# An attention and FFN layer on one core: maxima, scores and side pieces in one pool of seven PSUM banks, and the second norm's root on GpSimd

## The chip, the cores and the metric

The kernel runs on one NeuronCore of a Trainium2 chip. The metric is the device time of one execution in microseconds (us), as the median of several runs. The engines are TensorE (PE in the rows, PEld for its weight loads), VectorE (DVE), ScalarE (ACT), GpSimd (POOL) and SyncE (SP, which issues most DMAs).

## What is computed

One transformer layer with conditioning, for x of shape (2, 1024, 256), 16 heads of 16 features and an FFN width of 1024, all in float32:

```python
xn = modulate(layernorm(x), shift_a, scale_a)
q, k, v = (xn @ wq + bq), (xn @ wk + bk), (xn @ wv + bv)     # 16 heads each
attn = softmax(q @ k.T / sqrt(16)) ; x = x + (attn @ v) @ wo + bo
xn = modulate(layernorm(x), shift_f, scale_f)                # the second norm
x = x + gelu(xn @ w1 + b1) @ w2 + b2
```

shift and scale come from `cond @ wt + bt`. A layernorm divides by sqrt(var + 1e-5).

## The kernel before

**Stages.** A head stage loads x and the weights, normalises the first tokens and makes the first transposes ("T"), the first Q and K blocks and some of V (L612 to L615). Then comes the attention, written as a software pipeline over 128 steps (16 pairs of heads times 8 chunks of 128 keys); the loop index s runs from -13 to 127 (L619 to L641). Then a tail: the rest of the output projection, the second norm of the second half of the tokens, and the FFN (L643).

**One step s of the attention.** For the step 13 ahead, PE computes four tiles of raw scores (L578, `score_max`), each 128 queries by 512 keys, whose row maxima VectorE takes (L845, `tile_max`). For the step 2 ahead it computes four tiles of scores again, now with the maximum subtracted in the product (L590, `score_exp`), and ScalarE writes their exponentials to SBUF (L697). For step s itself it multiplies the exponentials with V into one accumulating bank (L607, `weigh_values`, "PV": 8 records for 4 matmuls). The order on PE is fixed: maximum tile 0 and score tile 0 (below: couple 0), couple 1, PV, couple 2, couple 3, and then the side work of the step. The two matmuls of a couple lie on different halves of the array's rows. Couples 0 and 1 stand ahead of PV, 2 and 3 behind it.

**Side work** is everything else that has to be done meanwhile, cut into pieces that are spread over steps (L173 to L197): "Q" and "K" pieces of later head blocks (L485), "V" (L496), "T" (transposes of normalised x, L475), "turn" (a transpose of the maxima, L503, once per pair), "out" (four transposes of a finished pair, L509, once per pair, at steps 8, 16, 24 and so on), "A" and "O" (the output projection, L516 and L527), "N" (transposes of the second norm's result, L535, at steps 91 to 94) and "H" (the FFN's first product, L569). In the tail come "Y" (the second product, also L569) and "Z" (transposes of the result, L563).

**PSUM.** There are 8 banks of 128 x 512 floats. Banks 4, 5 and 6 are a ring for the maximum tiles: tile t waits until VectorE has read tile t - 3 (L576, L577). Bank 7 is PV's. Banks 0 to 3 hold score tiles and side pieces. Which of them a tile takes is settled when the program is written, by `plan()` (L220 to L253): it walks the PE's order and gives each item the bank whose last holder was read earliest, counted in reads. `bank_free` (L261) turns the last holder into a semaphore wait that PE makes ahead of the item.

**The second norm.** VectorE adds the O pieces to x and takes means and variances of the first 8 token tiles in steps 76 to 86 (`moments2`, `variance2`, L883 and L887). At step 87 ScalarE takes the square roots (L660, `deviation2`), at step 88 VectorE the reciprocals (L899, `reciprocal2`), then GpSimd normalises 8 tiles (L313) for the N pieces. For the other 8 tiles the same happens in the tail, with the normalising on VectorE (L942): ScalarE takes the root after the eighth Gelu of the first 512 tokens. ScalarE holds the tables of one set of functions at a time; where the next function is of another set the trace has an ACT_TABLE_LOAD.

**The tail on VectorE.** For each 512 tokens it splits eight hidden tiles into a high and a low part (L923, L925); after the fourth of them it reads the Z pieces of the 512 tokens before (L946 to L948, L880).

Of the kernel before, what the change touches and what calls it, by code (L numbers as in the profile page):

```python
# [11 lines left out]
P = 128  # L12
EPS = 1e-5
# [9 lines left out]
def layer_program(nc, x, cond, ln1_w, ln1_b, ln2_w, ln2_b, wq, bq, wk, bk, wv, bv, wo, bo,  # L23
# [22 lines left out]
    SCORE_ORDER = (1, 0, 3, 2)  # L46
    SCALE = float(HD) ** -0.5
# [5 lines left out]
    with ExitStack() as ctx:  # L53
# [38 lines left out]
        rstd = sb("rstd", [P, NT], F32)  # L92
        neg_half = sb("neg_half", [P, 2, 2, 2 * TB], F32)
# [4 lines left out]
        with ExitStack() as first_use:  # L98
# [25 lines left out]
        MAX_BANK, MAX_BANKS, PV_BANK = 4, 3, 7  # L124
# [25 lines left out]
            sem("stats2_step"), sem("var2_ready"), sem("std2_ready"), sem("rstd2_ready"))  # L150
        xhat2_ready = sem("xhat2_ready")
# [41 lines left out]
        DEV2_STEP = 87  # L193
# [22 lines left out]

        def reader(item):
            return "hidden" if item[0] == "H" else "vector" if item[0] in ON_VECTOR else "scalar"

        def plan():  # L220
            used = {n: (n, None) for n in range(4)}
            clock = 8

            def visit(piece):
                nonlocal clock
                item, i = piece[:-1], piece[-1]
                if i == 0:
                    n = min(used, key=lambda m: used[m][0])
                    bank[item], before[item] = n, used[n][1]
                    used[n] = (10 ** 6, item)  # L230
                if i == PIECES.get(item[0], 1) - 1:

                    used[bank[item]] = (clock + (40 if item in early_hidden else 0), item)
                    clock += 1
                    place[item] = len(order[reader(item)]) + 1
                    order[reader(item)].append(item)

            for piece in head_work:
                visit(piece)
            for s in range(-LEAD, STEPS):  # L240
                if s + LEAD == STEPS - 1:
                    for t in range(4 * STEPS - MAX_BANKS, 4 * STEPS):
                        used[MAX_BANK + t % MAX_BANKS] = (clock, ("max", t))
                        clock += 1
                if 0 <= s + AHEAD < STEPS:
                    for j in SCORE_ORDER:
                        visit(("E", s + AHEAD, j, 0))
                for piece in side_work[s]:
                    visit(piece)
            used[PV_BANK] = (clock, ("pv", PAIRS - 1))  # L250
            clock += 1
            for piece in tail_work:
                visit(piece)  # L253
# [7 lines left out]
        def bank_free(item):  # L261
# [4 lines left out]
            if last[0] == "max":  # L266
                return [(smax_read, last[1] + 1)]
# [105 lines left out]
        def _(pool):  # L373
# [33 lines left out]

            def split_weight(i, high, low, w):
# [11 lines left out]
            split_block(3)  # L420
            pool.wait_ge(rstd2_ready, 1)
# [4 lines left out]
            for tg in range(TG):  # L426
                for c in range(DC):
                    split(("N", tg, c))

        @block.tensor  # L430
        def _(pe):
# [187 lines left out]
            for s in range(-LEAD, STEPS):  # L619
# [8 lines left out]
                for side in range(2):  # L628
                    for h in range(2):
                        if maxima:  # L630
                            score_max(unit, side, h)
                        if scores:
                            score_exp(step, SCORE_ORDER[2 * side + h])
                    if side == 0 and s >= 0:
                        weigh_values(s)

                    if side == 0 and not scores and s < 0:
                        for piece in side_work[s][:1]:
                            side_piece(*piece)
                for piece in side_work[s][0 if scores or s >= 0 else 1:]:  # L640
                    side_piece(*piece)  # L641
# [5 lines left out]
        def _(act):  # L647
# [76 lines left out]
            for s in range(-LEAD, STEPS):  # L724
# [16 lines left out]
                if s == DEV2_STEP:  # L741
                    deviation2(0)
# [9 lines left out]
            deviation2(1)  # L752
# [12 lines left out]
        def _(dve):  # L765
# [75 lines left out]
            def tile_max(unit, side, h):  # L841
                p, qc = divmod(unit, TB)
                tile = 4 * unit + 2 * side + h
                dve.wait_ge(smax_psum, tile + 1)
                nc.vector.tensor_reduce(neg_half[:, p % 2, side, TB * h + qc:TB * h + qc + 1],  # L845
                                        psum[:, MAX_BANK + tile % MAX_BANKS, :], axis=AX_X, op=ALU.max,
# [50 lines left out]
            def reciprocal2(b):  # L897
                dve.wait_ge(std2_ready, b + 1)
                nc.vector.reciprocal(rstd[:, b * TB:(b + 1) * TB], std[:, b * TB:(b + 1) * TB]).then_inc(rstd2_ready, 1)  # L899
                dve.wait_ge(rstd2_ready, b + 1)  # L900

            for s in range(-LEAD, STEPS):
                unit = s + LEAD
                if unit < STEPS:
                    for side in range(2):
                        for h in range(2):
                            tile_max(unit, side, h)
# [9 lines left out]
                if s == DEV2_STEP + 1:  # L917
# [55 lines left out]
```

## Time and profile before

| what | value |
|---|---|
| median of 3 runs | 551.42 us (549.7 to 556.72) |
| the profiled execution's own time | 551.14 us |
| its span, first to last instruction | 549.3 us |
| mean granted TensorE clock | 0.973 |
| busy: PE / DVE / ACT / POOL | 94% / 75% / 63% / 14% of the span |

The span is 1.8 us shorter than the time of the same execution. A busy share is an average over stages with different limits, and a PE that is busy is not at its peak, since the ends of matmuls are modelled. All times below are in us from the start of the span.

### The profile page before, as it was taken

Reading aid. Unit: us, or ns where it says so; the run is one execution under the profiler, and the core shown is the slowest. Engines: PE = TensorE matmul, PEld = TensorE weight load, DVE = VectorE, ACT = ScalarE, POOL = GpSimd, SP = SyncE. Lnnn points to the kernel's source line nnn. Section 1 sums busy time; section 2 is a strip of 40 time slices with the busy share of each in tenths; the row PEclk is TensorE's granted clock in tenths of the full one; section 3 lists DMA queues with packets and bytes.
Section 4 is the critical chain, followed back from the end, with each engine's and each line's share of the span. In section 5 each row is a group of like instructions: output and inputs, shape, how many; then the busy total and the mean of one; then the engine's idle time right before and its main releaser. Section 6 shows DMA issues by size and latency. Waiting matters only on the chain.

```text
span 549.3 us, 7830 instructions
## 1 busy us (share of the span) xinstructions
PE 514.9 (94%) x2876; PEld 239.8 (44%) x2876; DVE 410.0 (75%) x772; ACT 344.7 (63%) x630; POOL 79.4 (14%) x77
## 2 busy tenths in 40 slices
PE   7879999989999999999999998999999999999996
PEld 3453543333333333333333442333333458888885
DVE  6546889999998789999878998899994038354270
ACT  1421357787777788778677768788787882524240
POOL 1401970000001250000121000840000000500000
PEclk9877989999999999999999999999999999999999
DMA  8088300404304042240404223140000000010011
GB/s 283 5 128 164 120 2 1 58 2 58 50 12 58 2 58 27 33 58 6 55 1 59 28 32 45 15 58 2 1 2 1 1 1 1 1 38 11 29 40 38
DMA packets 12094, 21.76 MB, mean 40 GB/s; under 512 B 2164, under 2 KB 8728, under 8 KB 11544
## 3 DMA queue, kind: packets, MB, share of 16 engines
q1 hardware_dynamic: 11120, 19.82, 21.2%
q10 hardware_dynamic: 936, 1.44, 1.1%
q8 instruction: 23, 0.38, 0.3%
q14 instruction: 15, 0.12, 0.1%
HBM read 6.44 MB, written 2.10 MB: 16 GB/s over the span
## 4 chain that ended last, share of the span: by engine, by line
PE 72%; DVE 21%; ACT 3%; issue 2%; DMA 1%; SPq 0%; DVEq 0%; ACTq 0%
PE psum L607 18%; PE psum L578 18%; DVE neg_half L845 17%; PE psum L569 16%; PE psum L485 7%; PE psum L590 4%; PE psum L527 3%; PE psum L496 2%; ACT probs L697 1%; DMA stack<-parts 1%; PE psum L509 1%; PE psum L516 1%; PE psum L535 1%; DVE attn L870 1%; PE psum L437 1%
## 5 line engine op out<-in xcount | busy, mean ns | idle before, releaser
L845 DVE TENSOR_REDUCE neg_half<-psum 128x1 f32<-128x512 f32 x512 | 322.0, 683 | 44.1 <-PE psum L578 43.6
L697 ACT ACTIVATE probs<-psum 128x512 f32<-128x512 f32 x512 | 269.6, 602 | 77.1 <-PE psum L590 77.0
L578 PE MATMUL psum<-stack 48*128 48x512 f32 x512 | 192.3, 464 | 20.2 <-DVE neg_half L845 14.9
L590 PE MATMUL psum<-stack 49*128 49x512 f32 x512 | 189.7, 458 | 0.3 <-DVE neg_half L845 0.3
L578 PEld LDWEIGHTS psum<-stack 48*128 48x128 f32 x512 | 82.0, 187 | 188.7 <-DVE neg_half L845 156.4
L607 PE MATMUL psum<-probs,v_sb 128*17 128x512 f32 x1024 | 136.2, 604 | 0.3 <-ACT probs L697 0.2
L590 PEld LDWEIGHTS psum<-stack 49*128 49x128 f32 x512 | 80.4, 185 | 12.7 <-ACT probs L697 10.3
L569 PE MATMUL psum<-xn_of,w_high 128*128 128x512 f32 x128 | 41.3, 403 | 0.0
L923 DVE CAST stack<-hid_full 128x512 fp32r<-128x512 f32 x32 | 13.7, 429 | 35.4 <-ACT hid_full L705 35.3
L569 PE MATMUL psum<-stack,w_high 128*128 128x512 f32 x128 | 39.6, 390 | 0.0
L391 POOL CAST parts<-full 128x512 fp32r<-128x512 f32 x12 | 7.4, 613 | 222.7 <-ACT full L675 189.5
L705 ACT ACTIVATE hid_full<-psum,cols 128x512 f32<-128x512 f32 x32 | 21.7, 691 | 26.8 <-PE psum L569 26.8
L607 PEld LDWEIGHTS psum<-probs,v_sb 128*17 128x17 f32 x1024 | 17.0, 95 | 38.1 <-ACT probs L697 25.0
L569 PEld LDWEIGHTS psum<-stack,w_high 128*128 128x128 f32 x128 | 24.0, 188 | 5.1
L569 PEld LDWEIGHTS psum<-xn_of,w_high 128*128 128x128 f32 x128 | 23.4, 188 | 5.5 <-issue 0.5
L867 DVE RECIPROCAL rsum<-psum 128x16 f32<-128x16 f32 x16 | 4.0, 250 | 28.8 <-PE psum L509 28.8
L569 PE MATMUL psum<-xn_of,w_low 128*128 128x512 f32 x64 | 25.2, 394 | 0.0
L569 PE MATMUL psum<-stack,w_low 128*128 128x512 f32 x64 | 24.9, 389 | 0.0
L675 ACT ACTIVATE full<-psum,cols 128x512 f32<-128x512 f32 x16 | 11.0, 688 | 21.8 <-PE psum L485 21.6
L485 PE MATMUL psum<-xn_t,wq_sb 128*128 128x512 f32 x32 | 20.9, 751 | 4.0 <-ACT xn_t L669 4.0
L925 DVE TENSOR_TENSOR stack<-hid_full,stack 128x512 fp32r<-128x512 f32 x32 | 23.2, 724 | 1.1
L692 ACT ACTIVATE mlp_out_t<-psum,cols 128x512 f32<-128x512 f32 x8 | 5.4, 687 | 28.6 <-PE psum L569 28.6
(80 smaller groups left out, 357.1 us busy)
## 6 DMA issues: line engine op xcount, KB each, us to landing
stack<-parts SPq DMA_DIRECT2D x93, 128.0 KB, 4.3
w_sb<-in_L_cond_w SPq DMA_DIRECT2D x2, 1024.0 KB, 7.5
out_dram<-x_sb SPq DMA_DIRECT2D x8, 256.0 KB, 2.3
x_sb<-in_x SPq DMA_DIRECT2D x3, 512.0 KB, 6.9
x_sb<-in_x ACTq DMA_DIRECT2D x1, 512.0 KB, 3.5
attn<-in_L_cond_wt_attn ACTq DMA_DIRECT2D x1, 512.0 KB, 6.1
attn<-in_L_cond_wt_ffn SPq DMA_DIRECT2D x1, 512.0 KB, 7.8
stack<-neg_max_t SPq DMA_DIRECT2D x32, 4.0 KB
```

The source lines that it names most:

```text
L485: mm = nc.tensor.matmul(to, (wq_sb if kind == "Q" else wk_sb)[:, piece, c * P:(c + 1) * P], xn_t[:, piece, tokens], start=(piece == 0), st ...
L527: last = nc.tensor.matmul(to[:, piece * D:(piece + 1) * D], attn_t[:, tg % 2, k, at:at + P], wo_sb[:, k, :], start=(k == 0), stop=(k == DC ...
L569: mm = nc.tensor.matmul(to, w[a], act[b], start=first and i == 0, stop=last and i == 2)
L578: nc.tensor.matmul(psum[:, MAX_BANK + tile % MAX_BANKS, :], stack_side(p, h, KS, 0)[:, qc * P:(qc + 1) * P], stack_side(p, h, KS, 1)[:, si ...
L590: nc.tensor.matmul(psum[:, bank["E", step, j], :], stack_side(p, h, KS + 1, 1)[:, kc * P:(kc + 1) * P], queries[:, half, :, :], start=True ...
L607: last = nc.tensor.matmul(psum[32 * j:32 * j + VW, PV_BANK, :], v_sb[:, b, kc, c * (H // DC) + head + j % 2, :], probs[:, step % PROBS, j, :],
L675: nc.scalar.activation(full[:, n % FULLS, :], src, ACT.Identity, bias=cols[:, col:col + 1]).then_inc(act_done, 1)
L697: nc.scalar.activation(probs[:, step % PROBS, j, :], psum[:, bank["E", step, j], :], ACT.Exp, scale=SCALE).then_inc(act_done, 1)
L705: nc.scalar.activation(hid_full[:, n % 4, :], psum[:, bank["H", tg, f], :], ACT.Gelu, bias=cols[:, B1 + f:B1 + f + 1]).then_inc(hid_full_r ...
L845: nc.vector.tensor_reduce(neg_half[:, p % 2, side, TB * h + qc:TB * h + qc + 1], psum[:, MAX_BANK + tile % MAX_BANKS, :], axis=AX_X, op=AL ...
L923: nc.vector.tensor_copy(hid_high[:, f, :], hid_full[:, n % 4, :]).then_inc(hid_high_ready, 1)
L925: nc.vector.tensor_tensor(hid_low[:, f, :], hid_full[:, n % 4, :], hid_high[:, f, :], ALU.subtract).then_inc(hid_ready, 1)
```

## The change

One pool of seven banks (0 to 6) now serves maximum tiles, score tiles and side pieces; PV keeps bank 7. `plan()` gets a clock per engine instead of a count of reads: an assumed cost for each item on PE (0.13 for a tile of a couple, 1.0 for PV, 0.9 for a Q, K, V or O piece, 1.4 for H), an assumed read time (0.6 for a maximum tile, 0.48 for a score tile), and reads in order on ScalarE and VectorE. The read of a Z piece is assumed to start as soon as VectorE's earlier reads of PSUM are done; the splits of hidden tiles are not in that clock. Each item takes the bank that this clock frees first, and waits for the read of that bank's last holder, be it a maximum tile, a score tile or a piece. The order of the work on PE stays what it was: the new `sequence(s)` yields the same list as the old loops (PV behind couple 1, side work at the end of the step), and the M_ORDER of the maxima is 0, 1, 2, 3 as before.

The second norm's root leaves ScalarE and VectorE: `deviation2` and `reciprocal2` go, and GpSimd adds EPS and raises to the power -0.5 (`root2`), ahead of its own normalising for the first 8 tiles, and between the splits of the N pieces of the first and the second half for the others; VectorE then waits for it in the tail.

```diff
@@ plan
-            used = {n: (n, None) for n in range(4)}
-            clock = 8
...
+            free, last = {n: 0.0 for n in range(7)}, {n: None for n in range(7)}
+            clock = {"pe": 0.0, "scalar": 0.0, "vector": 0.0, "hidden": 0.0}
+
+            def visit(piece, cost):
                 item, i = piece[:-1], piece[-1]
                 if i == 0:
-                    n = min(used, key=lambda m: used[m][0])
-                    bank[item], before[item] = n, used[n][1]
-                    used[n] = (10 ** 6, item)
+                    n = min(free, key=lambda m: free[m])
+                    clock["pe"] = max(clock["pe"], min(free[n], HELD))
+                    bank[item], before[item] = n, last[n]
+                    free[n], last[n] = HELD, item
+                clock["pe"] += cost
                 if i == PIECES.get(item[0], 1) - 1:
...
+                    start = max(clock["pe"] + FILL, clock[who])
+                    clock[who] = start + (0.0 if who == "hidden" else READ.get(item[0], 0.6))
+                    free[bank[item]] = start + READ.get(item[0], 0.6) + BACK
+                    if item in early_hidden:
+                        free[bank[item]] += 50.0
@@ bank_free
-            if last[0] == "max":
-                return [(smax_read, last[1] + 1)]
+            if last[0] == "M":
+                _, unit, side, h = last
+                return [(smax_read, 4 * unit + M_ORDER.index(2 * side + h) + 1)]
@@ gpsimd
+            def root2(b):
+                tiles = slice(b * TB, (b + 1) * TB)
+                pool.wait_ge(var2_ready, TB * (b + 1))
+                nc.gpsimd.tensor_scalar(std[:, tiles], mean_var[:, tiles, 1], EPS, None, ALU.add).then_inc(std2_ready, 1)
+                pool.wait_ge(std2_ready, b + 1)
+                pool.wait_ge(minus_half_made, 1)
+                nc.gpsimd.tensor_tensor(rstd[:, tiles], std[:, tiles], minus_half[:, :], ALU.pow).then_inc(rstd2_ready, 1)
...
             split_block(3)
+            nc.gpsimd.memset(minus_half[:, :], -0.5).then_inc(minus_half_made, 1)
+            root2(0)
             pool.wait_ge(rstd2_ready, 1)
             for t in range(TB):
                 normalise2(nc.gpsimd, t)
             pool.wait_ge(w_split, 2)
             for tg in range(TG):
+                if tg == 2:
+                    root2(1)
                 for c in range(DC):
                     split(("N", tg, c))
@@ tensor, score_max
-                tile = 4 * unit + 2 * side + h
-                if tile >= MAX_BANKS:
-                    pe.wait_ge(smax_read, tile - MAX_BANKS + 1)
-                nc.tensor.matmul(psum[:, MAX_BANK + tile % MAX_BANKS, :],
+                for free in bank_free(("M", unit, side, h)):
+                    pe.wait_ge(*free)
+                nc.tensor.matmul(psum[:, bank["M", unit, side, h], :],
@@ scalar
-            def deviation2(b):
-                act.wait_ge(var2_ready, TB * (b + 1))
-                nc.scalar.activation(std[:, b * TB:(b + 1) * TB], mean_var[:, b * TB:(b + 1) * TB, 1],
-                                     ACT.Sqrt, bias=eps_col[:, 0:1]).then_inc(std2_ready, 1)
...
-                if s == DEV2_STEP:
-                    deviation2(0)
...
-            deviation2(1)
@@ vector
-            def reciprocal2(b):
-                dve.wait_ge(std2_ready, b + 1)
-                nc.vector.reciprocal(rstd[:, b * TB:(b + 1) * TB], std[:, b * TB:(b + 1) * TB]).then_inc(rstd2_ready, 1)
-                dve.wait_ge(rstd2_ready, b + 1)
...
-                if s == DEV2_STEP + 1:
-                    reciprocal2(0)
...
-            reciprocal2(1)
+            dve.wait_ge(rstd2_ready, 2)
             for t in range(TB, NT):
                 normalise2(nc.vector, t)
```

## Rows read from the trace of the kernel before

**Rows 1.** The waits: who waited for whom, us in total, times, longest.
```profile
PEld psum L578 <- DVE neg_half L845: 156.4, 235, 1.7
DVE neg_half L845 <- PE psum L578: 43.6, 114, 5.3
```

**Rows 2.** Timeline of a plain step: start, us, engine, line, operation, [idle before <-releaser].
```profile
209.94 0.50 PE L578 MATMUL psum<-stack 48*128 48x512 f32 x1
210.48 0.69 DVE L845 TENSOR_REDUCE neg_half<-psum 128x1 f32<-128x512 f32 x1 [0.20 <-PE psum L578]
210.51 0.60 ACT L697 ACTIVATE probs<-psum 128x512 f32<-128x512 f32 x1 [0.62 <-PE psum L590]
...
211.22 0.50 PE L578 MATMUL psum<-stack 48*128 48x512 f32 x1 [0.31 <-DVE neg_half L845]
...
211.66 0.62 PE L607 MATMUL psum<-probs,v_sb 128*17 128x512 f32 x4
...
212.64 0.50 PE L578 MATMUL psum<-stack 48*128 48x512 f32 x1
```

**Rows 3.** Timeline of the next step: four reads in a row on each reader.
```profile
213.18 2.49 DVE L845 TENSOR_REDUCE neg_half<-psum 128x1 f32<-128x512 f32 x4 [0.21 <-PE psum L578]
213.21 2.06 ACT L697 ACTIVATE probs<-psum 128x512 f32<-128x512 f32 x4 [0.63 <-PE psum L590]
```

**Rows 4.** Timeline of a late step, without maxima: the last score tile ahead of PV.
```profile
437.75 0.50 PE L590 MATMUL psum<-stack 49*128 49x512 f32 x1
438.18 0.62 PE L607 MATMUL psum<-probs,v_sb 128*17 128x512 f32 x4
```

**Rows 5.** Timeline of PE in a step with a Q piece, couple 2 to couple 2.
```profile
182.65 0.50 PE L578 MATMUL psum<-stack 48*128 48x512 f32 x1
...
183.32 1.12 PE L485 MATMUL psum<-xn_t,wq_sb 128*128 128x512 f32 x2
...
186.03 0.50 PE L578 MATMUL psum<-stack 48*128 48x512 f32 x1
```

**Rows 6.** Timeline of PE: PV of steps 17 and 18, behind an out piece's step.
```profile
126.94 0.62 PE L607 MATMUL psum<-probs,v_sb 128*17 128x512 f32 x4
...
129.75 0.62 PE L607 MATMUL psum<-probs,v_sb 128*17 128x512 f32 x4
```

**Rows 7.** The chain that ended last, 336 to 348: start, us, what.
```profile
336.15 1.03 PE psum L607 x8
...
338.80 1.28 ACT L660
...
340.41 1.28 ACT L697
...
344.62 1.57 PE psum L607 x8
...
347.90 0.98 PE psum L607 x8
```

**Rows 8.** Timeline of VectorE and GpSimd: the eighth variance, and the normalising behind the root.
```profile
336.12 0.17 DVE L889 BATCH_NORM_AGGREGATE mean_var<-bn 128x2 f32<-128x6 f32 x1
...
344.44 9.67 POOL L313 TENSOR_SCALAR xn_t<-x_sb,mean_var,rstd 128x256 f32<-128x256 f32 x8 [54.12 <-DVE rstd L899]
```

**Rows 9.** Timeline of VectorE and PE in the tail: variances, normalising, N pieces.
```profile
461.29 0.36 DVE L889 BATCH_NORM_AGGREGATE mean_var<-bn 128x2 f32<-128x6 f32 x4
...
466.04 2.68 DVE L313 TENSOR_SCALAR xn_t<-x_sb,mean_var,rstd 128x256 f32<-128x256 f32 x8
...
470.19 1.91 PE L535 MATMUL psum<-ident,xn_t 128*128 128x128 f32 x16
```

**Rows 10.** Timeline of the tail, second 512 tokens: the sixth H piece and VectorE's Z reads.
```profile
482.54 0.63 PE L569 MATMUL psum<-xn_of,w_high 128*128 128x512 f32 x2
...
483.20 1.28 DVE L880 TENSOR_TENSOR x_sb<-psum,x_sb 128x512 f32<-128x512 f32 x2
```

**Rows 11.** Timeline of VectorE ahead of the attention, in the steps with T pieces.
```profile
57.27 6.07 DVE L845 TENSOR_REDUCE neg_half<-psum 128x1 f32<-128x512 f32 x10 [0.19 <-PE psum L578]
```

More of the change, by code:

```diff
@@ L215, in layer_program, with split_side, sequence @@
         order = {"scalar": [], "vector": [], "hidden": []}
+        HELD, FILL, BACK = 1e6, 0.4, 0.15
+        READ = {"M": 0.6, "E": 0.48, "turn": 0.3, "out": 0.8}
+        def split_side(s):
+            return s < -AHEAD and bool(side_work[s])
+        def sequence(s):
+            unit, step = s + LEAD, s + AHEAD
+            maxima, scores = unit < STEPS, 0 <= step < STEPS
+            line = []
+            for couple in range(4):
+                if couple == PV_AT and s >= 0:
+                    line.append("PV")
+                if couple == W_AT and not split_side(s):
+                    line.append("W")
+                if couple == 2 and split_side(s):
+                    line.append("W0")
+                if maxima:
+                    line.append(("M", M_ORDER[couple]))
+                if scores:
+                    line.append(("E", couple))
+            if PV_AT == 4 and s >= 0:
+                line.append("PV")
+            if W_AT == 4 or split_side(s):
+                line.append("W")
+            return line
@@ L238, in plan @@
             for piece in head_work:
-                visit(piece)
+                visit(piece, 0.9)
             for s in range(-LEAD, STEPS):
[L241 to L251, printed above, removed]
+                unit, step = s + LEAD, s + AHEAD
+                for token in sequence(s):
+                    if token == "PV":
+                        clock["pe"] += 1.0
+                    elif token == "W":
+                        for piece in side_work[s][1 if split_side(s) else 0:]:
+                            visit(piece, 0.9 if piece[0] in "QKVO" else 0.5)
+                    elif token == "W0":
+                        for piece in side_work[s][:1]:
+                            visit(piece, 0.9)
+                    else:
+                        kind, couple = token
+                        if kind == "M":
+                            visit(("M", unit) + divmod(couple, 2) + (0,), 0.13)
+                        else:
+                            visit(("E", step, SCORE_ORDER[couple], 0), 0.13)
@@ L252, in plan @@
+            free[PV_BANK], last[PV_BANK] = clock["pe"] + 1.0, ("pv", PAIRS - 1)
             for piece in tail_work:
-                visit(piece)
+                visit(piece, {"H": 1.4, "Y": 0.7}.get(piece[0], 0.6))
         plan()
@@ L627, in _ @@
                     pe.wait_ge(max_row_in[p % 2], 32 * (p // 2 + 1))
[L628 to L634, printed above, removed]
+                for token in sequence(s):
+                    if token == "PV":
                         weigh_values(s)
-                    if side == 0 and not scores and s < 0:
+                    elif token == "W":
+                        for piece in side_work[s][1 if split_side(s) else 0:]:
+                            side_piece(*piece)
+                    elif token == "W0":
                         for piece in side_work[s][:1]:
                             side_piece(*piece)
-                for piece in side_work[s][0 if scores or s >= 0 else 1:]:
-                    side_piece(*piece)
+                    else:
+                        kind, couple = token
+                        if kind == "M":
+                            score_max(unit, *divmod(couple, 2))
+                        else:
+                            score_exp(step, SCORE_ORDER[couple])
             for piece in tail_work:
@@ L904, in _ @@
                 if unit < STEPS:
[L905 to L907 removed]
+                    for couple in M_ORDER:
+                        tile_max(unit, *divmod(couple, 2))
                     if unit % TB == TB - 1:
```

23 lines of the change are left out of this document (12 added, 11 removed).

## The prediction, made before the changed kernel ran

> **What bounds the kernel now.** I read the waits first, then the timeline of one plain attention step, then those of the other kinds of step, then the chain through the bubble near 340 us and the tail. The list of waits says that PE's maximum tiles wait for VectorE's reads (156.4 us of idle weight load), while VectorE in turn waits 43.6 us for PE [rows 1]. Two engines that wait for each other are a closed loop, and a plain step shows it whole [rows 2]: PE starts couple 2 at 209.94; VectorE begins its maximum at 210.48 (0.54 later) and needs 0.69; 0.05 after that, at 211.22, PE may start the maximum of couple 1 of the next step, which has waited 0.31 for just this bank (tile t waits for tile t - 3); PV starts 0.44 later, at 211.66; and 0.98 later, at 212.64, couple 2 comes round. 0.54 + 0.69 + 0.05 + 0.44 + 0.98 = 2.70 us, the length of a plain step. No engine is full in it. VectorE's four maxima take 2.49 with a first record of 0.69, so 0.60 apart, 2.4 a step; ScalarE's four exponentials take 2.06, so 0.49 apart, under 2.0 a step [rows 3].
>
> Other steps are bounded differently. With a Q piece PE goes from couple 2 to couple 2 in 186.03 - 182.65 = 3.38 without a gap [rows 5]: PE-bound; K and O pieces are alike, and steps with A, N or out pieces take about 2.9, also without a gap. The step behind an out piece takes 129.75 - 126.94 = 2.81 [rows 6]: VectorE has the out piece to read, its maxima come late, and the same ring holds PE. Two steps hold the second norm's root on ScalarE [rows 7]: two table loads of 1.28 with a 0.30 root between; PV comes at 336.15, then two steps on at 344.62, then at 347.90. The tail is PE's, back to back.
>
> **The change, part by part.**
>
> *The pool in plain steps.* I followed the planner's rule through its table. In a plain step it settles into: maximum tiles wait for the tile four before, of the same couple, or for a score tile long read; the score tiles share three banks, so that the score of couple 1 waits for the exponential of couple 2 of the step before. The loop of rows 2 through VectorE is thus cut (a lag of 4 is 2.4 of VectorE's time and comes in time), and one through ScalarE takes its place. Its length comes from the same rows: couple 2 at 209.94, exponential from 210.51 (0.57) for 0.60, release 0.05, then the lone score to PV 0.43 (437.75 to 438.18 [rows 4]), PV 0.98. Sum 2.63 against 2.69: 0.06 less. There are 44 such intervals between PVs in steps 2 to 112, so 2.6 us. In 8 steps behind a turn, and 4 others, the second score waits instead for couple 2's maximum: the old loop, 2.69 to 2.72, a loss of 0.2 in all. Bounds for a plain step: 2.39 (VectorE full) and 2.70 (nothing gained); I take 2.63, since each term is a row.
>
> *The steps behind an out piece.* Nine are like that of rows 6 (2.81). There the second couple now waits for couple 2's exponential, which VectorE's reads don't delay: 2.63. 9 x 0.18 = 1.6 us; at worst 2.70, 1.0. Two steps behind the moments are late in the same way, estimated alike: 0.3.
>
> *The steps with pieces.* PE-bound, so no gain: some 40 steps. Their new waits (the third couple on the fourth maximum of the step before, the fourth on the same step's first) are all over by the time PE comes to them, since the piece itself gives the readers 0.6 to 1.1 more. One interval (73 to 74) waits for the fourth exponential and loses about 0.15.
>
> *The root off ScalarE.* PV to PV over two steps was 8.47 (336.15 to 344.62) and the next 3.28 [rows 7]. Without the loads the three would take 2.63, 2.9 (an out piece) and 2.63: 3.6 less, of which 0.06 is counted above, so 3.5. VectorE's wait for the root goes with it. By the Trainium skill, "ScalarE: Activation LUTs", section "Table sets: the hidden batching unit", an exp followed by a sqrt means two loads of some 5.3 us together, and by that this term would be near 6; the rows have 1.28 each, and the measurement decides. In the tail the root's load stands beside PE's H and Y pieces, and PE never waits there: nothing.
>
> *The root on GpSimd.* Added: a memset, an add and a power on 128 x 8. The trace shows no power. GpSimd's normalising takes 9.67 for 8 tiles of 256 columns with two operations [rows 8], 4.7 ns a column, so 0.04 for 8 columns is the lower end; as dear as a whole tile it is 1.2. I take 1.2; nothing bounds it from above but its cover. That cover: the eighth variance is done at 336.29 [rows 8], just behind PV of step 87; N's first piece stands 12.4 us behind that PV (2.63 + 2.9 + 2.63 + 2.63, then couples 2 and 3); four normalised tiles take 4.8. So 7.4 us are free. In the tail the variances are done at 461.65, VectorE starts its normalising at 466.04, has the first four of eight tiles 1.4 later, and PE takes them up only at 470.19 [rows 9]: 4.4 + 2.7, about 7.0 us free. Nothing else is queued behind the power on GpSimd but this normalising and the N splits; behind VectorE's new wait stand its normalising and all its splits. Cost zero.
>
> *Ahead of the attention.* In the steps with T pieces VectorE's ten reads in 6.07 are 0.60 apart [rows 11]: it is full, and PE waits. The pool lets PE run five tiles ahead instead of three, so up to 2 x 0.6 = 1.2 can be gained before V pieces bound PE again, or nothing if the read of a piece is late; I take 0.7.
>
> *The tail.* The planner's clock leaves out the splits of hidden tiles on VectorE, and one wait falls into that hole: in the second 512 tokens the sixth H piece gets the bank of the first Z piece. VectorE reads that at 483.20 to 483.89, behind its fourth split (the record of two reads is 1.28, one 0.68) [rows 10]. PE wants the bank at 482.54. It would start at 483.94: 1.4 us lost, straight on the path, since H pieces and all behind them are back to back and the read hangs on the fourth Gelu and not on the root. The last N piece waits for the first one's read: 0.1. In the third and fourth 512 tokens the Z banks go to pieces ten places later: nothing. The tail costs 1.5; between 0 (if VectorE comes to Z earlier) and 2.5.
>
> **Sum.** Against the profiled execution: span 549.3 - 2.6 + 0.2 - 1.6 - 0.3 + 0.15 - 3.5 - 0.7 + 1.5 = 542.5. With the 1.84 around the span (551.14 - 549.3) 544.3 us. The profiled time is 0.28 under the median of 551.42, so against that median it is some 7 us, 1.3%, less. About 2% (11 us) is what a measurement of this kernel can tell from no change.
>
> **Rivals.**
>
> *A. The pool gains nothing in plain steps.* ScalarE's loop is only 0.06 shorter than VectorE's; if a lone score on PE or its release is 0.06 dearer than rows 2 and 4 say, or if maxima and exponentials fall out of step, the step stays 2.69. Then the root counts (3.5) and the late steps come down to the plain ones (1.0 and 0.2), less 1.65: 549.3 - 3.1 + 1.84 = 548.0. For it: it takes one small term. Against: every term is read off.
>
> *B. More banks fill VectorE.* It has a gap of 0.20 in each plain step, the same each time [rows 2, 3]. If three score banks turn out enough, the step is VectorE's 2.39 plus the turn and out reads, say 2.45: another 0.18 on some 56 steps, 10 us: 534. The Trainium skill, "Perfetto Trace Analysis", section "Optimization Strategy", says that the same gap recurring on the engine that should be saturated can mean too little PSUM for the next tile; by that rule this case would be the likely one. The gap is there as the rule wants it, but the table gives the scores only three banks, and the loop through ScalarE does not care for VectorE.
>
> *C. Slower: the power is slow on GpSimd.* Place: the N pieces of step 91 and of the tail, each with all of PE behind it. Price: p - 7.4 and p - 7.0 for a power of p us. It eats the 7.1 us gained from p = 10.8 on; at 20 us it would be 570. For it: no row of a power, and a normalised tile takes GpSimd 1.2 where VectorE needs 0.34 [rows 8, 9]. Against: it would have to be 1.3 us per column, nearly 300 times the dearest column that the rows have.
>
> *D. The table's waits bite elsewhere* (a bank in the head or in the last 12 steps as in the tail): 2 to 4 us given back, 547. It differs from A in the profile, not in the class.
>
> **Chances.** Forecast 0.58, A 0.16, D 0.12, B 0.09, C 0.05. Only B is faster by over 2% (below 540.4), and 0.02 of the forecast's own spread: 0.11. Slower by over 2% needs p above 16.3 (7.1 + 11 us, shared by two places): 0.04. The rest, 0.85, lies within 2%. Range: from 540.0 (the forecast with the head's full 1.2 and a tail that loses nothing, and 1.5 for the spread of runs) to 549.5 (A and D), which leaves out B and C.
>
> **What would show it.** Right: plain steps of 2.63 with PE's last idle before PV ended by ScalarE's exponentials (L697) and no longer by L845; the step behind an out piece at 2.63; the steps with Q pieces still 3.38; no table load near 340 and a time there of 8.2 for three steps; a gap of about 1.4 us on PE ahead of the sixth H piece of the second 512 tokens; the power under 7 us. Wrong: plain steps of 2.69 or 2.45, waits for GpSimd ahead of L535, or a tail without that gap.

## The result, and the profile after

The changed kernel takes 544.34 us (median of 4 runs, 543.46 to 544.62) against 551.73 for the kernel before in the same comparison (549.7 to 556.72): ratio 0.985, 95% interval 0.981 to 0.990. The profiled execution took 544.22 us, its span is 542.4. The forecast was 544.3 with a span of 542.5.

The list of waits of the changed kernel, to be laid beside [rows 1] (us in total, times, longest):

```profile
PEld psum L636 <- ACT probs L751: 72.9, 111, 0.9
PEld psum L636 <- DVE neg_half L896: 58.4, 77, 1.7
...
DVE neg_half L896 <- PE psum L636: 35.2, 79, 5.2
PEld psum L648 <- ACT probs L751: 29.2, 61, 0.9
```

The one wait of 156.4 us for VectorE has become two: the larger part of what PE waits ahead of a maximum tile (L636) now ends with an exponential, and there is a new one of 29.2 us ahead of score tiles (L648), 61 times, also for exponentials. That second one is the new loop. Timeline of a plain step of the changed kernel, beside [rows 2]:

```profile
209.87 1.05 PE L665 MATMUL psum<-probs,v_sb 128*17 128x512 f32 x8
...
210.86 0.50 PE L636 MATMUL psum<-stack 48*128 48x512 f32 x1
...
211.42 2.06 ACT L751 ACTIVATE probs<-psum 128x512 f32<-128x512 f32 x4 [0.57 <-PE psum L648]
...
212.07 0.18 PEld L648 LDWEIGHTS psum<-stack 49*128 49x128 f32 x1 [0.45 <-ACT probs L751]
...
212.50 1.05 PE L665 MATMUL psum<-probs,v_sb 128*17 128x512 f32 x8
...
213.49 0.50 PE L636 MATMUL psum<-stack 48*128 48x512 f32 x1
```

Couple 2 starts at 210.86, ScalarE takes its score at 211.42 (0.56), needs 0.60, and 0.05 later, at 212.07, PE loads the weights for the score of couple 1, which has stood 0.45 for that bank. PV follows at 212.50 and couple 2 again at 213.49: 2.63.

GpSimd around the root (start, us), beside [rows 8]:

```profile
333.69 0.25 POOL L458 TENSOR_SCALAR std<-mean_var 128x8 f32<-128x8 f32 x1 [46.06 <-DVE mean_var L940]
334.03 1.67 POOL L461 TENSOR_TENSOR rstd<-std,minus_half 128x8 f32<-128x8 f32 x1
335.81 9.65 POOL L359 TENSOR_SCALAR xn_t<-x_sb,mean_var,rstd 128x256 f32<-128x256 f32 x8
```

The power takes 1.67 us here and 2.07 in the tail, more than the 1.2 of the forecast and far under the cover. Timeline of PE and VectorE in the second 512 tokens of the tail, beside [rows 10]:

```profile
474.06 0.40 PE L628 MATMUL psum<-xn_of,w_low 128*128 128x512 f32 x1
475.63 0.73 PE L628 MATMUL psum<-xn_of,w_high 128*128 128x512 f32 x2 [1.17 <-DVE x_sb L931]
...
474.89 1.28 DVE L931 TENSOR_TENSOR x_sb<-psum,x_sb 128x512 f32<-128x512 f32 x2
```

PE stands 1.17 us ahead of the sixth H piece, until VectorE has read the first Z piece. From start to start this is 1.57 us (474.06 to 475.63), where such a pair otherwise follows after 0.23.

**Where the time went.** From the starts of all 128 PVs in both timelines (an interval k runs from the PV of step k-1 to that of step k), the head to the first PV, and the tail from the last PV:

| term | forecast, us | measured, us |
|---|---|---|
| head, to the first PV | -0.7 | -0.94 (79.49 to 78.55) |
| plain intervals | -2.6 (44) | -2.16 (34 of 0.063) |
| intervals held by a maximum (12) | +0.2 | -0.01 (all 2.69) |
| intervals held by ScalarE's copy (9) | among the 44 | -0.08 (2.68 to 2.69) |
| behind an out piece (9) | -1.6 | -1.54 |
| behind the moments | -0.3 | -0.62 |
| interval 74 | +0.15 | +0.22 |
| root bubble (89, 90) | -3.5 | -3.51 |
| tail | +1.5 | +1.55 |
| intervals 1 and 2 | none | +1.05 |
| interval 115 | none | -0.80 |
| sum | -6.8 | -6.84 (span: -6.88) |

### The profile page after: what moved, and what is told of

Read it like the earlier page. It is cut to its first block, busy times and chain, and to the rows that moved or that the text cites. A ratio compares the mean times of both kernels' runs of the same rounds, so it can differ in the third digit from the quotient of the medians.

```text
span 542.4 us, 7826 instructions
## 1 busy us (share of the span) xinstructions
PE 522.0 (96%) x2876; PEld 247.8 (46%) x2876; DVE 409.1 (75%) x770; ACT 338.4 (62%) x624; POOL 83.9 (15%) x82
## 4 chain that ended last, share of the span: by engine, by line
PE 89%; DVE 5%; ACT 4%; issue 1%; DVEq 0%; ACTq 0%
PE psum L665 23%; PE psum L636 20%; PE psum L628 16%; PE psum L648 12%; PE psum L544 7%; PE psum L555 3%; DVE neg_half L896 3%; PE psum L586 3%; ACT probs L751 2%; PE psum L568 2%; ACT out_t L791 1%; PE psum L594 1%; PE psum L575 1%; PE psum L496 1%; PE psum L562 1%
## 5 line engine op out<-in xcount | busy, mean ns | idle before, releaser
L648 PE MATMUL psum<-stack 49*128 49x512 f32 x512 | 185.9, 454 | 1.4
L636 PE MATMUL psum<-stack 48*128 48x512 f32 x512 | 174.1, 449 | 5.5 <-issue 3.1
L636 PEld LDWEIGHTS psum<-stack 48*128 48x128 f32 x512 | 80.2, 187 | 149.9 <-ACT probs L751 72.9
L648 PEld LDWEIGHTS psum<-stack 49*128 49x128 f32 x512 | 79.3, 186 | 35.6 <-ACT probs L751 29.2
```

What stands on the lines that cost most here:

```text
L636: nc.tensor.matmul(psum[:, bank["M", unit, side, h], :], stack_side(p, h, KS, 0)[:, qc * P:(qc + 1) * P], stack_side(p, h, KS, 1)[:, side ...
L648: nc.tensor.matmul(psum[:, bank["E", step, j], :], stack_side(p, h, KS + 1, 1)[:, kc * P:(kc + 1) * P], queries[:, half, :, :], start=True ...
```

## Experiments

**The root alone, and the pool alone.** The first kernel is the one before with `root2` on GpSimd and the old banks; the second is the changed one with the root put back (cut to the main lines):

```diff
-                nc.gpsimd.tensor_tensor(rstd[:, tiles], std[:, tiles], minus_half[:, :], ALU.pow).then_inc(rstd2_ready, 1)
...
+                if s == 87:
+                    deviation2(0)
...
```

> The kernel before with the root alone moved to GpSimd; the banks stay as before. Theory (the root's share is the bubble of two table loads): span 549.3 - 3.5 = 545.8, time about 547.7; no table load near 340, plain steps still 2.69, the step behind an out piece still 2.81, no gap ahead of the sixth H piece of the second 512 tokens. Rival (the bubble only closes together with the new banks, since ScalarE or VectorE is late there anyway): less than 1 us gained, 550.5.

> The changed kernel with the second norm's root back on ScalarE and VectorE; the pool of seven banks stays. Theory (pool and root add up): span 542.4 + 3.5 = 545.9, time about 547.8; plain steps 2.63, two table loads near 340, the gap of 1.2 ahead of the sixth H piece still there. Rival (the pool gives nothing of its own, rival A of the prediction): plain steps 2.69 and 550 or more.

The root alone: 550.42 us against 553.41, ratio 0.993 (0.989 to 0.997), span 547.3. Intervals 89 to 91 fell from 11.76 to 8.41, so 3.35 are gained there, with no table load near 340; plain intervals stay 2.69, those behind an out piece 2.79 to 2.82. The span fell by only 2.0 because its first two intervals were 1.3 longer than before (7.88 against 6.55); what these do is taken up below. So the time alone, 550.42, can't part theory from rival here; the intervals do. The pool alone: 547.44 us, ratio 0.987 (0.981 to 0.994), span 547.9, plain intervals 2.63. Both rivals fall. But in these traces the two parts don't simply add. With the pool, the stretch with the same two table loads is longer: intervals 89 to 91 take 5.75 + 4.08 + 3.40 = 13.23, against 11.76 before and 8.18 in the changed kernel. Timeline of the pool alone:

```profile
336.11 1.28 ACT L706 ACT_TABLE_LOAD   x1
...
337.41 0.40 PE L623 MATMUL psum<-stack 48*128 48x512 f32 x1
...
337.73 1.28 ACT L743 ACT_TABLE_LOAD   x1
339.02 2.06 ACT L743 ACTIVATE probs<-psum 128x512 f32<-128x512 f32 x4
339.67 0.50 PE L635 MATMUL psum<-stack 49*128 49x512 f32 x1 [1.87 <-ACT probs L743]
...
341.83 1.91 PE L652 MATMUL psum<-probs,v_sb 128*17 128x512 f32 x8
...
345.91 1.84 PE L652 MATMUL psum<-probs,v_sb 128*17 128x512 f32 x8
```

PE stands 1.87 us for ScalarE, and then two PVs take 1.91 and 1.84 where one takes 1.05. Windows of the same stretch (us; busy time and count of PE, PEld, DVE, ACT and POOL; granted clock, DMA share, GB/s):

```profile
335.00:340.00 5.00, 3.13 (x18) 0.98 (x14) 3.88 (x7) 4.94 (x9) 0.00 (x0) 1.00 0.80 105
340.00:345.00 5.00, 5.00 (x23) 1.90 (x22) 2.58 (x6) 2.63 (x6) 3.28 (x3) 0.57 0.50 54
345.00:350.00 5.00, 5.00 (x28) 1.44 (x26) 3.74 (x8) 3.40 (x8) 5.00 (x5) 0.75 0.00 0
```

PE was busy for 3.13 of the 5 us ahead, and then the granted clock is 0.57 and 0.75 (in the kernel before 0.74 and 0.92 in the same two windows): it fell to its lower level, 1.2 GHz, for part of both. The stall itself is as long in the kernel before:

```profile
342.36 1.12 PE L509 MATMUL psum<-ident,out_t 128*128 128x128 f32 x4 [1.86 <-ACT probs L697]
```

Interval 89, which holds it, is 5.75 here and 5.78 there. The surplus lies in the two intervals behind it (4.08 and 3.40, against 3.27 and 2.70 there), where PE has no idle time and, by an estimate from these window clocks with levels of 0.50 and 1.00, runs at the lower level for some 6.8 us in place of 3.4. So by these traces the root is worth 5.05 us in the pool and 3.35 in the old banks; nearly all of the difference is the lower clock behind the stall, the rest the shorter steps of the pool. Whether the pool or this one execution makes that spell longer is not shown: by the times, the two parts together (ratio 0.985) do not gain more than singly (0.993 and 0.987).

**The cover of the root.** Five more powers into a spare tile ahead of each real one; the third line below stood there already.

```diff
+                for n in range(5 * b, 5 * b + 5):
+                    nc.gpsimd.tensor_tensor(idle[:, n * TB:(n + 1) * TB], std[:, tiles], minus_half[:, :], ALU.pow)
                 nc.gpsimd.tensor_tensor(rstd[:, tiles], std[:, tiles], minus_half[:, :], ALU.pow).then_inc(rstd2_ready, 1)
```

> The changed kernel with five more powers of 128x8 into a spare tile ahead of each real one, so that the root is some 8.7 us later on GpSimd for the first 8 token tiles and some 10.7 us later for the others. Theory (the root has a cover of 7.4 and 7.0 us, of which it now uses about 2.1 and 2.5): add and powers take about 10.8 and 13.2, so 3.4 us are lost ahead of the first N piece and 6.2 in the tail, span about 552. Rival (the cover is longer, since other work could fill it): under 2 us in all, 544. Rival (there is no cover; the root stands on the path already): the whole 19.4, 562.

553.13 us in a single run, span 551.3. Timeline of GpSimd and PE:

```profile
333.39 0.25 POOL L459 TENSOR_SCALAR std<-mean_var 128x8 f32<-128x8 f32 x1 [46.03 <-DVE mean_var L943]
333.72 8.09 POOL L463 TENSOR_TENSOR idle<-std,minus_half 128x8 f32<-128x8 f32 x5
341.77 1.64 POOL L464 TENSOR_TENSOR rstd<-std,minus_half 128x8 f32<-128x8 f32 x1
...
348.50 0.63 PE L597 MATMUL psum<-ident,xn_t 128*128 128x128 f32 x4 [3.10 <-POOL xn_t L360]
...
468.70 1.06 PE L597 MATMUL psum<-ident,xn_t 128*128 128x128 f32 x8 [3.98 <-DVE xn_t L360]
```

Ten us from the add to the end of the power, and PE stands 3.10 ahead of the first N piece: the cover is 6.9, for 7.4 in the forecast. In the tail the root takes 11.0 and PE stands 3.98 and 0.23, a cover of 6.8 for 7.0; the tail grows by 6.1 in all, since the first matmuls behind the stall run at the lower clock (granted 0.50 from 471 to 473 us; 1.20 for a pair of 0.62). 3.1 + 6.1 is close to the 3.4 + 6.2 of theory, but in the tail that is luck: theory took the root to be 13.2 there and had no term for the clock. With the 11.0 that it took, theory's 7.0 of cover gives 4.0, near the 4.2 that PE stands, and the clock makes up the other 1.9.

**The tail's wait.** The planner's clock takes the bank of a Z piece to be free later:

```diff
+                    if item[0] == "Z":
+                        free[bank[item]] += 6.0
```

> The changed kernel with 6.0 added in the planner's clock to the time at which the bank of a Z piece comes free, so that another bank goes to the sixth H piece of the second 512 tokens. Theory (that piece waits for VectorE's read of Z): the gap of 1.2 goes, and the one of 0.1 at the last N piece may go with it; time 544.3 - 1.2 = about 543.1, and nothing before 440 changes. Rival (the piece would be late all the same, for its weights or its hidden tile): no change, 544.3.

542.52 us, ratio 0.979 (0.973 to 0.986). The groups of H matmuls, of the changed kernel and then of this one (busy, mean ns, idle before):

```profile
L628 PE MATMUL psum<-xn_of,w_high 128*128 128x512 f32 x128 | 41.4, 404 | 1.2 <-DVE x_sb L931 1.2
```

```profile
L630 PE MATMUL psum<-xn_of,w_high 128*128 128x512 f32 x128 | 41.3, 404 | 0.0
```

The idle time of 1.2 is gone, and the tail from the last PV is 104.54 for 105.96, the 104.4 of the kernel before again. The span, 537.6, fell by more than these 1.4: there the first PV came 1.06 earlier and intervals 1 and 2 were 2.64 and 2.63, in steps that this edit leaves as they are.

**What sets the plain step.** One kernel takes each maximum over half the columns, the other each exponential (a single run each; the diffs show only that line).

```diff
-                                         psum[:, bank["M", unit, side, h], :], axis=AX_X, op=ALU.max,
+                                         psum[:, bank["M", unit, side, h], 0:256], axis=AX_X, op=ALU.max,
```
```diff
-                nc.scalar.activation(probs[:, step % PROBS, j, :], psum[:, bank["E", step, j], :], ACT.Exp,
+                nc.scalar.activation(probs[:, step % PROBS, j, 0:256], psum[:, bank["E", step, j], 0:256], ACT.Exp,
```

> The changed kernel with every maximum taken over 256 of the 512 columns of its tile (the exponentials are scaled down to stay in range; their number and size are the same). VectorE's maxima become much shorter. Theory (a plain step is ScalarE's loop: exponential of couple 2, score of couple 1, PV): plain steps stay 2.63, only the steps behind a turn and those that VectorE still held come down from 2.69 to 2.63 or to PE's own length; span 540 to 542. Rival B of the prediction (VectorE sets the step): plain steps fall to 2.5 or less, span 535 or less.

> The changed kernel with every exponential taken over 256 of the 512 columns (the other columns of the probabilities are set once; PE's work is unchanged). Theory (ScalarE's loop sets the step): with some 0.25 less for the exponential of couple 2 the loop is 2.38, and the plain steps fall to the next bound, VectorE's 2.40 to 2.45; the span falls by 0.18 or more on some 55 steps, to about 532. Rival (PE itself needs 2.63 a step): no change in plain steps, span 542.

Timeline with half maxima, PV to PV:

```profile
207.83 1.42 DVE L896 TENSOR_REDUCE neg_half<-psum 128x1 f32<-128x256 f32 x4 [0.99 <-PE psum L636]
...
208.51 0.18 PEld L648 LDWEIGHTS psum<-stack 49*128 49x128 f32 x1 [0.45 <-ACT probs L751]
...
208.94 1.05 PE L665 MATMUL psum<-probs,v_sb 128*17 128x512 f32 x8
...
211.58 1.05 PE L665 MATMUL psum<-probs,v_sb 128*17 128x512 f32 x8
```

VectorE has 1 us less to do in a step, and the step is 2.64 with the same wait of 0.45 for ScalarE; only the intervals that a maximum still held fall, eight behind a turn from 2.69 to 2.63 or 2.64 and four others (96 and 102 to 104) to 2.42 or 2.43. (The time, 544.65 us, doesn't show this gain: intervals 1 to 3 took 4.08, 4.07 and 3.87 there, at a granted clock of 0.50 from 80 to 90 us.) Rival B is out. Timeline with half exponentials:

```profile
198.47 12.27 DVE L902 TENSOR_REDUCE neg_half<-psum 128x1 f32<-128x512 f32 x20
...
200.65 1.05 PE L670 MATMUL psum<-probs,v_sb 128*17 128x512 f32 x8
...
202.20 1.35 ACT L756 ACTIVATE probs<-psum 128x256 f32<-128x256 f32 x4 [1.06 <-PE psum L651]
...
202.63 0.18 PEld L651 LDWEIGHTS psum<-stack 49*128 49x128 f32 x1 [0.16 <-ACT probs L756]
203.06 1.05 PE L670 MATMUL psum<-probs,v_sb 128*17 128x512 f32 x8
```

The step is 2.41, the whole kernel 530.32 us. An exponential of 256 columns takes 0.38 by its group, so the loop by its own terms is 0.57 + 0.38 + 0.05 + 0.43 + 0.98 = 2.41, and PE still waits 0.16 for ScalarE. But VectorE now has its maxima one behind another, 20 in 12.27, so some 2.4 for four: the two bounds meet here, and the run does not show which of them ends the fall. What it shows is that the 2.63 was ScalarE's. The intervals behind a turn rose to 2.95; a likely reason, not tested, is that the planner knows nothing of the shorter reads.

**Can the loop be broken?** Between two PVs stand eight tiles, and the pool has seven banks. So one bank must be filled, read and filled again inside that stretch, and the cheapest such pair, score of couple 2 and score of couple 1, is the 2.63. This is an argument from the count; the next runs test it. A PV in two blocks would part the eight tiles into four and four. The first try cut it by matmuls (the main line of the edit):

```diff
-                        weigh_values(s)
+                        weigh_values(s, {"PV": (0, 1, 2, 3), "PVa": (0, 1), "PVb": (2, 3)}[token])
```

> The changed kernel with PV in two halves of two matmuls, behind couple 1 and behind couple 3, in steps that have maxima and no side work. Theory (between a PV and the next stand eight tiles, for which there are seven banks, so one bank must be read and refilled inside that stretch, and the 2.63 follow from it; two short blocks break the stretch up): the plain steps fall to 2.40 to 2.50, VectorE's or PE's own length, some 40 steps less 0.15 to 0.2: 536 to 538. Rival (each change between couples and PV costs PE a fill, so two halves cost more than the wait they save): plain steps 2.63 or longer, 544 to 548.

578.73 us, ratio 1.046 (1.039 to 1.052). Timeline:

```profile
211.63 1.04 PE L668 MATMUL psum<-probs,v_sb 128*17 128x512 f32 x4
212.60 0.50 PE L639 MATMUL psum<-stack 48*128 48x512 f32 x1
...
213.28 1.04 PE L668 MATMUL psum<-probs,v_sb 128*17 128x512 f32 x4
```

A half of two matmuls (4 records) holds PE for 0.97 (211.63 to 212.60), as long as four. The four matmuls of a PV write to four groups of 32 partitions and run side by side, so leaving out two saves nothing. The Trainium skill has this in "TensorE: Matmul & The Clock Gate", Part 3: Packing small matmuls: matmuls whose outputs lie in different groups of 32 partitions run at the same time. These rows agree with it. Theory priced a half wrongly. The rival had the direction, for another reason than the fill it named, and not the size: the plain steps rose to 3.25 to 3.28. The second try cut by columns, all four matmuls over 256 queries each time (the main line):

```diff
-                    last = nc.tensor.matmul(psum[32 * j:32 * j + VW, PV_BANK, :],
+                    last = nc.tensor.matmul(psum[32 * j:32 * j + VW, PV_BANK, slice(*cols)],
```

> The changed kernel with PV cut by columns: all four matmuls over the first 256 queries behind couple 1, over the other 256 behind couple 3, in steps with maxima and no side work (not the first and last of a pair). In the run that cut PV by matmuls each half took 0.97, as long as a whole PV, so its four matmuls run side by side and a half by columns should be the shorter one. Theory (eight tiles between two PVs and seven banks make the 2.63): a half takes 0.5 to 0.6, the loop through ScalarE is 2.63 - 0.45 and no longer decides, and the plain steps fall to 2.41 to 2.50 (VectorE's length, or PE's with a second set of weights); some 40 steps less 0.13 to 0.22: 536 to 539. Rival (a half costs nearly a whole block again, by its weights and fill, 0.8 or more): plain steps 2.9 or longer and 550 or more.

545.99 us, ratio 0.986 (0.978 to 0.994): no better than the changed kernel, and yet the step is what theory wanted:

```profile
209.55 0.63 PE L668 MATMUL psum<-probs,v_sb 128*17 128x256 f32 x8
210.10 0.50 PE L639 MATMUL psum<-stack 48*128 48x512 f32 x1
...
210.77 0.63 PE L668 MATMUL psum<-probs,v_sb 128*17 128x256 f32 x8
211.33 0.50 PE L639 MATMUL psum<-stack 48*128 48x512 f32 x1
...
212.00 0.63 PE L668 MATMUL psum<-probs,v_sb 128*17 128x256 f32 x8
```

0.55 + 0.67 + 0.56 + 0.67 = 2.45, with PE busy throughout and VectorE without a gap as well. The gain came almost only in intervals 5 to 7 of a pair (0.18 each). In most pairs intervals 2 and 3 rose to 2.74 to 2.76 and interval 4 to 3.12. These are the steps in which VectorE has the out piece and the turn to read as well, and the trace has waits for both readers there; they were not taken apart further. So the cut went where it gains, with the tail's remedy (the line that picks the steps):

```diff
+            halves = maxima and not side_work[s] and s > 0 and 4 <= s % TB <= 6
```

> The changed kernel with PV cut by columns in steps 4, 5 and 6 of a pair alone (no side work), where the run with cuts in all plain steps gained 0.17 to 0.19 a step, and with the later Z bank in the tail. Theory (the losses of that run came from the table's pattern in steps 1 to 3 of a pair, where VectorE is late with the out piece and the turn, and not from the cut): some 27 steps less 0.18, 4.9, and 1.4 in the tail, span about 536 with the same clock ahead of the attention, 538 as a time. Rival (the step behind the cuts, with the copy or the turn, gives the gain back whatever the place): 543.

536.38 us (534.56 to 539.59), ratio to the kernel before 0.970 (0.965 to 0.975); the changed kernel on the same chip took 544.28. Span 533.9. 27 intervals fell, 25 of them by 0.17 to 0.19 and those at 102 and 103 by 0.24 and 0.25, 5.1 in all; the intervals behind them are as they were; the tail is 104.5. The rest of the 8.5 us against the first profile of the changed kernel lies in intervals 1 and 2 (2.3) and the head (-0.4). By the Trainium skill, "Perfetto Trace Analysis", section "Optimization Strategy", a gap that recurs on the engine that should be saturated can mean too little PSUM for the next tile. The traces agree: one pool in place of a ring of three and a set of four took 0.06 off the step, and a cut that needs fewer banks at a time another 0.18.

**Intervals 1 and 2.** They were 1.05 us longer than before in the changed kernel, and 2.3 shorter in the run with the tail's remedy, with the same instructions. Windows of the changed kernel, as profiled first and in the run below:

```profile
75.00:80.00 5.00, 5.00 (x20) 1.54 (x20) 4.76 (x8) 3.97 (x8) 4.41 (x1) 0.78 0.00 0
80.00:85.00 5.00, 5.00 (x24) 1.76 (x22) 2.49 (x4) 2.11 (x4) 0.00 (x0) 0.54 0.00 2
```

```profile
75.00:80.00 5.00, 5.00 (x24) 2.24 (x26) 4.80 (x9) 4.91 (x11) 4.92 (x2) 1.00 0.00 0
80.00:85.00 5.00, 4.74 (x32) 1.67 (x24) 4.84 (x9) 3.59 (x9) 0.99 (x1) 1.00 0.00 2
```

> The changed kernel again, beside the version above on one chip. Every theory: 544 as before; it shows how far the time and the granted clock at 75 to 90 us vary with nothing changed.

> The changed kernel with five more matmuls of 256 columns, on zeros, into PV's bank ahead of the second and the fourth couple of the two steps before the first PV and ahead of the second couple of step 0. Theory (the lower granted clock at 75 to 85 us, .78 and .54, follows from PE's gaps at the turn into the attention, and it costs 1.1 us in the first two intervals between PVs): granted clock there above .9, intervals 1 and 2 back to about 2.7 and 3.8 or less, 543. Rival (the clock falls whatever PE does there, or the added matmuls cost what they give): no change or up to 1 us slower.

> The changed kernel with the last eight V pieces spread one to a step over steps -6 to 1 in place of two to a step over -6 to -3, so that full-height matmuls stand among the couples of the steps around the first PV, and no work is added. Theory (the granted clock falls to .78 and .54 at 75 to 85 us where PE has nothing but couples of 48 rows for four steps; in the run with added matmuls it stayed at 1.00): clock 1.00 in 75 to 90, the first two intervals between PVs 2.4 us shorter together less what V adds to steps 0 and 1, the last PV some 2 us earlier: 542. Rival (the later V pieces only move work behind the first PV, and VectorE, not PE, bounds the steps that lose them): clock 1.00, but the last PV where it is or up to 1 us later, 544 to 545.

The changed kernel again: 544.28 us, ratio 0.985 (0.979 to 0.990). The granted clock was 1.00 where it had been 0.78 and 0.54, and intervals 1 and 2 were 2.63 each instead of 4.08 and 3.53. Of the profiles in which PE's instructions are the same up to there, three (this run, the tail's remedy, the best) have 5.26 or 5.27 for the two intervals together, and four (the changed kernel, the pool alone, the slow root, the half maxima, where only the read is shorter) 7.4 to 8.2. The five added matmuls and the later V pieces,

```diff
+                nc.tensor.matmul(psum[:, PV_BANK, 0:256], out_t[:, 0:P], out_t[:, 0:256], start=True, stop=True)
```
```diff
-        spread(-LEAD + 7, 2, pieces(*[("V", tg, pr) for tg in (2, 3) for pr in range(2)]))
+        spread(-LEAD + 7, 1, pieces(*[("V", tg, pr) for tg in (2, 3) for pr in range(2)]))
```

also had a clock of 1.00 from 75 to 90 (the V pieces 0.72 from 65 to 70), but their first PV came 2.6 and 2.1 later, and the last at 436.46 and 437.73 against 436.47: nothing gained (543.61 us, ratio 0.981, 0.975 to 0.988; 544.35 us, ratio 0.984, 0.976 to 0.992). The rival came nearer in both, in the second with 1.3 for its 1 us. And since the clock held at 1.00 in one execution of the unchanged instructions too, these two runs don't show that the added matmuls kept it up.

## Why the prediction was right

The bound was read rightly: two loops through PSUM banks, one through VectorE that the pool cuts, one through ScalarE that takes its place. Half maxima changed nothing in a plain step, and half exponentials brought it to 2.41, the loop's own sum, which is also where VectorE is full. The plain step came out at 2.63, each term within 0.01 of its row.

The root bubble (3.5 forecast, 3.51 measured) and the tail's wait (1.5 forecast, 1.55 measured) were the other two large terms, and both were tried alone (3.35 in the old banks, and 1.42 back with the later Z bank). The root's cover was 6.9 and 6.8 for 7.4 and 7.0. The price taken for the power, 1.2, was too low by 0.5 to 0.9; the cover made that worth nothing. Rival C did not come. With the root made 10 and 11 us long, its formula (p - 7.4 and p - 7.0) gives 2.6 and 4.0; PE stood 3.1 and 4.2. The whole loss was 9.2, since the formula leaves out the lower clock behind the stall in the tail, 1.9.

What the forecast got wrong nearly cancelled, and that the sum came within 0.1 of the span is luck: two profiles of the changed kernel itself have spans of 542.4 and 541.4.

- "There are 44 such intervals": 34. One of the ten is interval 2, taken up below. Behind each step that copies out_t, ScalarE's copy (0.59) stands ahead of couple 2's exponential, so nine intervals stayed at 2.68 to 2.69, with half maxima too. The step that failed is the count: ScalarE's loop was taken as free of ScalarE's own other work. Timeline of such a step of the changed kernel, where the exponential starts 0.62 behind couple 2 (121.78) in place of 0.56, and PE stands 0.51:

```profile
121.92 0.59 ACT L791 COPY out_t<-psum 128x512 f32<-128x512 f32 x1
122.40 2.07 ACT L751 ACTIVATE probs<-psum 128x512 f32<-128x512 f32 x4
123.06 0.18 PEld L648 LDWEIGHTS psum<-stack 49*128 49x128 f32 x1 [0.51 <-ACT probs L751]
```

- The loss of 0.2 in steps held by the maximum loop didn't come; they stayed what they were.
- Interval 115, where the maxima end, gained 0.80, which the forecast had no term for. In the kernel before, PE stood there for a maximum ahead of the last score tile (0.71 for its weights, at 417.39); in the changed kernel no tile of that interval waits. The intervals behind the moments gained 0.3 more than forecast; why was not measured.
- Intervals 1 and 2 lost 1.05 by the granted clock; the same kernel's second profile lost nothing there. The head's 0.94 is no firmer: in profiles of kernels whose head is the same the first PV stands between 77.5 and 79.8. The forecast's 0.7 is therefore neither confirmed nor refuted.
- The sum treated root and pool as independent. In the traces they are not (3.35 in the old banks, 5.05 in the new ones), though the times don't show it. The forecast's 3.5 came right because it is the difference of the same two kernels: the bubble taken out of the kernel before, with the pool's steps in its place.
- The ends of the range don't follow from the terms given for them: 544.3 less 0.5, 1.5 and 1.5 is 540.8 and not 540.0, and A and D together would be 550 or more. Nothing hangs on it at 544.34.

Rival A (no gain in plain steps), B (VectorE's step) and D (waits elsewhere in the table) are each shown wrong by a row: 2.63, the half maxima, and the tail as the place of the one new wait of a microsecond.

## What to carry to other kernels

When PE waits for a bank, write the loop as a sum of durations, and when banks are pooled, count the tiles between two blocks that PE cannot interrupt against the banks: with one bank too few the next reader's loop takes over, and the gain is the difference of the two sums, here 0.06 of 2.69. The block was shortened here by cutting the dimension in which it streams; matmuls that ran side by side cost the same two at a time as four at a time. A bank planner that left one engine's work out of its clock gave one bank away too early, and a late release for that one kind of piece mended it.

## What the runs showed of the hardware that was not expected

- A power of 128x8 on GpSimd takes 1.6 to 2.1 us (1.67, 2.07, and 8.09 for five), some 40 times the lower bound of 0.04 that the normalising suggested. An add of the same shape takes 0.25 to 0.33, so it is the power that is dear; how its time grows with the columns no run shows.
- Two PV matmuls on two groups of 32 columns hold PE for 0.97 us, four for 0.98; four over half the columns 0.55.
- The granted clock at 75 to 85 us was 0.78 and 0.54 in one execution and 1.00 in both windows in another, with the same instructions. What decides it stays open; it moves intervals 1 and 2 by 2.3 us.
- A stall of PE of the same length (1.86 and 1.87 us, for ScalarE's table loads) was followed by a granted clock of 0.74 and 0.92 in one kernel's two windows and of 0.57 and 0.75 in the other's, and the two intervals behind it were 1.5 us longer there. With the longer root, the clock stayed at 1.00 behind the stall of 3.10 us (346 to 352 us) and was 0.50 behind the one of 3.98 (471 to 473 us). What decides it stays open.
